# Subtracting the low parts of rotated Q and K on GpSimd instead of VectorE

## The chip, the core and the metric

The kernel runs on one core of a Trainium2 chip. The metric is the device time of one execution in microseconds (us). A core has five engines with an instruction queue each, which run side by side and meet only at semaphores: TensorE (PE in the profile, its weight loads PEld), VectorE (DVE), ScalarE (ACT), GpSimd (POOL) and SyncE (SP), which here only issues DMAs. Each queue is served in the order in which it was written, so an instruction that waits holds everything behind it.

## What is computed

Eight sequences of 512 tokens with 128 features are normalised and go through two layers whose outputs are added to the input: a linear attention with decay (16 heads of 8), and a block of softmax attention (16 query heads of 64, 4 key heads) followed by a mixture of 8 experts. The change touches the softmax attention alone, there the rotary step on Q and K:

```python
cos, sin = _rotary_tables(t, K)
q = q * cos + _neg_half(q) * sin
k = k * cos + _neg_half(k) * sin
scores = jnp.einsum('btghk,bThk->bghtT', qg, k)
scores = jnp.where(mask, scores, -jnp.inf) / np.float32(np.sqrt(K))
p = jax.nn.softmax(scores, axis=-1)
out = jnp.einsum('bghtT,bThv->btghv', p, v).reshape(b, t, HQ * V)
```

## The kernel before

One loop body handles one sequence ("batch"). `body_steps` writes out a list of steps for the 16 query heads, and **every engine walks through this one list in the same order**, doing its part of each step and skipping the others; semaphore counts worked out from the list (`at(...)`) tie the parts together. For each head n the main steps are M (score matmuls on PE, L772 to L774, then the row maximum on DVE into `negm`, L1161), X (exponential on ACT, L1006), D (reciprocal of the row sums on DVE, then its spread into `rden_q` on POOL, L668), S (transposes on PE, L787, copied by ACT, L1018) and V (product with the values, PE L800, scaled on DVE into `oT`, L1174). Around them stand side steps: the linear attention (LP to LY; its elementwise products LK and LO on POOL, L691 and L696, its scans LS on DVE, L1182), the router (LG, G2, G3, PC, P2, P3, RA, RK), the normalisation of the next sequence (LNA to XN), and the projections of Q and K.

There are ten projections per batch, in the order Q0, K0, Q1, Q2, Q3, Q4, K1, Q5, Q6, Q7, each for two heads and 512 tokens (a 128x512 tile). They are made ahead of the heads that use them. One projection goes through these steps, spread over two heads of the list:

- Q or K: PE multiplies; DVE multiplies the result by cosine into `rot` (L1323) and by sine into `r_sin` (L1324).
- SP then issues four DMAs that exchange the halves of `r_sin` into `r_swap` (L555).
- QR or KR: POOL adds, `rot = rot + r_swap` (L661).
- QH or KH: ACT rounds `rot` to the shorter matmul format, `row_h` (L1052).
- QL or KL: DVE subtracts, `row_l = rot - row_h` (L1330), the low part that rounding left out.
- SP issues four (Q, L562 to L565) or eight (K, L574 and L575) DMAs that spread `row_h` and `row_l` to `qs`, or to `kh` and `klo`, which the score matmuls read.

`rot`, `row_h` and `row_l` have two buffers each, taken in turn (`turn_of`), so projection k writes into the buffer of projection k-2. In the list, the low part stands two places behind the rounding:

```python
put(n, at, (kind, rel, i))
put(n, at + 6, (kind + "R", rel, i))
later, rel = (n + 1, rel) if n + 1 < HQ else (0, rel - 1)
put(later, at + 2, (kind + "H", rel, i))
put(later, at + 4, (kind + "L", rel, i))
```

After the eight batches, the experts are run over sorted tokens; no step of the change stands there.

Of the kernel before, what the change touches and what calls it, by code (L numbers as in the profile page):

```python
# [9 lines left out]
ALU = mybir.AluOpType  # L10
# [227 lines left out]
def attention_kernel(nc, x, w_lin, w_lout, w_att, w_out, w_up, w_down, w_router, g1, rows, consts, out):  # L238
    ctx = ExitStack()
    with ctx:  # L240
# [48 lines left out]
        rot = sb("rot", [P, 2, T])  # L289
# [194 lines left out]
        def when(eng, semaphore, value):  # L484

            if value is not None:
                eng.wait_ge(semaphore, value)
# [147 lines left out]
        @block.gpsimd  # L635
        def _(pool):
            nc.gpsimd.memset(half[:, :], -0.5).then_inc(s_half, 1)
            pool.wait_ge(s_half, 1)

            nc.gpsimd.memset(ob_zero[:, :], 0.0).then_inc(s_half, 1)  # L640
            pool.wait_ge(s_half, 2)
            for i in range(NS // SG):
                pool.dma_start(sxv[i].rearrange("p k d -> p k d"),
                               ob_zero[:, :].unsqueeze(1).to_broadcast([P, SG, D])).then_inc(s_zero, 16)
            pool_own = [(s_half, 2)]

            def body(b, which):
                def at(name, kind, rel, i):
                    return order.value(b, which, name, kind, rel, i)


                own = pool_own[0]
                for kind, rel, i in order.steps[which]:
                    if kind in ("QR", "KR"):

                        when(pool, *own)
                        own = (s_rot, at("rot", kind, rel, i))
                        pool.wait_ge(s_ed, at("ed", kind[0], rel, i))
                        pool.wait_ge(*swapped(b, rel, kind[0], i))
                        r = turn_of(kind[0], i)  # L660
                        nc.gpsimd.tensor_tensor(rot[:, r, :], rot[:, r, :], r_swap[:, r, :], ALU.add).then_inc(s_rot, 1)  # L661
                    if kind == "D":

                        pool.wait_ge(s_rden, at("rden", kind, rel, i))
                        pair, a = i // 2, i % 2
                        r, k = before(pair, 1, HQ // 2)
                        when(pool, s_fill, at("fill", "RR", rel + r, k))
                        nc.gpsimd.tensor_copy(rden_q[:, :, a, :],  # L668
                                              rden[:, i % NH, :].unsqueeze(2).to_broadcast([P, NT, HD])).then_inc(s_wr, 1)
                    if kind in ("LR", "ZB"):  # L670

                        when(pool, *own)
                        own = (s_wide, at("wide", kind, rel, i))
                        if kind == "LR":
                            pool.wait_ge(s_beta, at("beta", "BE", rel, 0))
                            when(pool, s_fill, at("fill", "ZR", rel - 1, 0))
                        else:
                            pool.wait_ge(s_ed, at("ed", "ZD", rel, 0))
                            pool.wait_ge(s_fill, at("fill", "LB", rel, 0))
                        if kind == "LR":  # L680
                            dst = wide[:, :, :].rearrange("p n (h d) -> p n h d", h=LH)
                            part = zb[:, 0].unsqueeze(3).to_broadcast([P, NT, LH, LD])
                        else:
                            dst = wide[:, :, :].rearrange("p n (d h) -> p n d h", h=LH)
                            part = rden_l[:, :, :].unsqueeze(2).to_broadcast([P, NT, LD, LH])
                        nc.gpsimd.tensor_copy(dst, part).then_inc(s_wide, 1)
                    if kind == "LK":

                        pool.wait_ge(s_vrep, 16 * (b + 1))
                        pool.wait_ge(s_lphi, at("lphi", "LE", rel, 1))  # L690
                        nc.gpsimd.tensor_tensor(seen[:, i, :], seen[:, i, :], kl, ALU.mult).then_inc(s_kv, 1)  # L691
                    if kind in ("LO", "ZO"):

                        pool.wait_ge(s_scan, at("scan", {"LO": "LS", "ZO": "ZS"}[kind], rel, i))
                        mine = seen[:, i, :] if kind == "LO" else z_w
                        nc.gpsimd.tensor_tensor(mine, mine, ql, ALU.mult).then_inc(s_seen, 1)  # L696
                    if kind in ROOTS:
                        when(pool, *own)
                        own = (s_rstd, at("rstd", kind, rel, i))

                        pool.wait_ge(s_var, at("var", kind, rel, i))
                        a, o = ROOTS[kind]
                        nc.gpsimd.tensor_tensor(st[:, o, :], st[:, a, :], half[:, :], ALU.pow).then_inc(s_rstd, 1)
                pool_own[0] = own

            run_bodies(pool, body)

            pool.wait_ge(s_zero, 16 * (NS // SG))
            pool.wait_ge(s_slot, 1)
            pool.wait_ge(s_xfl, 16)  # L710
            for t in range(B * NT):
                pool.indirect_dma_start(sorted_x[:, :], bass.IndirectOffsetOnAxis(ap=slot[:, t:t + 1], axis=0),  # L712
                                        xf_all[:, t, :], None).then_inc(s_scat, 16)

            pool.wait_ge(s_yst, 16 * (NS // SG))
            for i in range(B):
                if i >= 2:
                    pool.wait_ge(s_fin, i - 1)
                for n in range(NT):
                    t = i * NT + n  # L720
                    pool.indirect_dma_start(yg[i % 2][:, n, :], None, sorted_y[:, :],
                                            bass.IndirectOffsetOnAxis(ap=slot[:, t:t + 1], axis=0))\
                        .then_inc(s_yg[i % 2], 16)
# [380 lines left out]
        def _(dve):  # L1104
# [13 lines left out]
            def body(b, which):  # L1118
                ring = order.ring(b, which)
                def at(name, kind, rel, i):  # L1120
                    return order.value(b, which, name, kind, rel, i)
# [33 lines left out]
                for step in order.steps[which]:  # L1155
# [20 lines left out]
                    if kind in ("LS", "ZS"):  # L1176

                        dve.wait_ge(s_ea, at("ea", "LB", rel, 0))
                        if kind == "LS":
                            dve.wait_ge(s_kv, at("kv", "LK", rel, i))  # L1180
                        mine = seen[:, i, :] if kind == "LS" else z_w
                        v.tensor_tensor_scan(mine, beta_w[:, :], seen[:, i, :] if kind == "LS" else kl, 0.0,  # L1182
                                             ALU.mult, ALU.add).then_inc(s_scan, 1)
                        continue
                    if kind in ("LNA", "LN", "LNR", "LM", "LMR", "XN", "XL", "BL", "BE", "LP", "LA", "LE", "ZD", "CN", "LY", "LYS",
                                "LYM", "LYR", "H1", "H1S", "H1R", "LG", "G2", "G3", "PC", "P2", "P3", "RA", "RK", "RB",
                                "RC", "R2", "Q", "QL", "K", "KL"):
                        dve.wait_ge(*own)
                    if kind == "LNA":

# [124 lines left out]
                    elif kind in ("Q", "K"):  # L1315

                        filled(step)
                        r = turn_of(kind, i)

                        turn, name = before(PROJ.index(f"{kind}{i}"), 2, len(PROJ))  # L1320
                        name = PROJ[name]
                        when(dve, s_rot, at("rot", name[0] + "R", rel + turn, int(name[1])))
                        v.tensor_tensor(rot[:, r, :], bk[:, :], const("cos_s"), ALU.mult)  # L1323
                        v.tensor_tensor(r_sin[:, r, :], bk[:, :], const("sin_s"), ALU.mult)\  # L1324
                            .then_inc(s_ed, 1)
                        own = (s_ed, at("ed", *step))
                    elif kind in ("QL", "KL"):
                        dve.wait_ge(s_hi, at("hi", kind[0] + "H", rel, i))
                        r = turn_of(kind[0], i)
                        v.tensor_tensor(row_l[:, r, :], rot[:, r, :], row_h[:, r, :], ALU.subtract).then_inc(s_low, 1)  # L1330
                        own = (s_low, at("low", *step))
                    elif kind == "LG":

                        filled(step)
                        emptied(v.tensor_tensor(lg[:, 0], bk[:, 0:NT * E].rearrange("p (n e) -> p n e", n=NT),
                                                row("router_b").unsqueeze(1).to_broadcast([P, NT, E]), ALU.add), step)
# [203 lines left out]
```

## Time and profile before

| what | value |
|---|---|
| three timed runs | 1298.07, 1308.27 (median), 1316.02 us |
| the profiled execution | 1306.14 us |
| its span (first to last instruction) | 1304.4 us |
| busy, share of the span: PE | 978.7 us, 75% |
| DVE | 887.4 us, 68% |
| ACT | 631.3 us, 48% |
| POOL | 479.0 us, 37% |

A share is an average over unlike stages. The eight batches fill the span from about 30 to 1090 us, one about every 124 us; then come the sorting and the experts. In the profile a wait is written as the instruction that stood idle, an arrow, and the work that released it.

### The profile page before, as it was taken

Reading aid. Unit: us, or ns where it says so; the run is one execution under the profiler, and the core shown is the slowest. Engines: PE = TensorE matmul, PEld = TensorE weight load, DVE = VectorE, ACT = ScalarE, POOL = GpSimd, SP = SyncE. Lnnn points to the kernel's source line nnn. Section 1 sums busy time; section 2 is a strip of 40 time slices with the busy share of each in tenths; the row PEclk is TensorE's granted clock in tenths of the full one; section 3 lists DMA queues with packets and bytes.
Section 4 is the critical chain, followed back from the end, with each engine's and each line's share of the span. In section 5 each row is a group of like instructions: output and inputs, shape, how many; then the busy total and the mean of one; then the engine's idle time right before and its main releaser. Section 6 shows DMA issues by size and latency. Waiting matters only on the chain. (4 is left out here: it accounts for less than half of the span.)

```text
span 1304.4 us, 20086 instructions
## 1 busy us (share of the span) xinstructions
PE 978.7 (75%) x6258; PEld 716.0 (55%) x6259; DVE 887.4 (68%) x1831; ACT 631.3 (48%) x1769; POOL 479.0 (37%) x472
## 2 busy tenths in 40 slices
PE   1587997799879977998798879888988862078810
PEld 1465676567656756666566656665666642034410
DVE  3479787878888877888787878887977853023312
ACT  1365664456546654665566446644664620033400
POOL 3228424432444244424442344235323512700054
PEclk9989997899979997999799879987998885589965
DMA  6573363236423632463246324632463223111134
GB/s 206 118 154 69 83 144 75 63 82 138 106 49 89 147 89 50 97 142 90 53 96 139 89 49 98 148 80 49 98 148 70 48 76 119 50 41 56 48 94 115
DMA packets 77553, 122.54 MB, mean 94 GB/s; under 512 B 14096, under 2 KB 33808, under 8 KB 76176
## 3 DMA queue, kind: packets, MB, share of 16 engines
q1 hardware_dynamic: 73456, 97.74, 31.4%
q10 hardware_dynamic: 1152, 16.78, 5.9%
q0 software_dynamic: 2848, 6.82, 1.7%
q8 instruction: 49, 0.80, 0.3%
q14 instruction: 48, 0.39, 0.1%
HBM read 34.26 MB, written 15.73 MB: 38 GB/s over the span
## 5 line engine op out<-in xcount | busy, mean ns | idle before, releaser
L1006 ACT ACTIVATE p_area<-bank,negm 128x128 f32<-128x128 f32 (+3 forms) x512 | 270.7, 530 | 159.6 <-DVE negm L1161 157.4
L1018 ACT ACTIVATE pt<-bank 128x384 f32<-128x384 f32 (+1 forms) x384 | 202.5, 528 | 157.2 <-PE bank L787 157.0
L1161 DVE TENSOR_REDUCE negm<-bank 128x1 f32<-128x128 f32 (+3 forms) x512 | 239.7, 481 | 56.3 <-PE bank L774 54.4
L772 PE MATMUL bank<-kh,qs 128*128 128x128 f32 (+3 forms) x512 | 209.5, 409 | 74.4 <-ACT p_area L1006 50.2
L787 PE MATMUL bank<-c_all,p_area 128*128 128x128 f32 x1280 | 220.9, 290 | 0.0
L668 POOL COPY rden_q<-rden 128x256 f32<-128x256 f32 x128 | 70.0, 547 | 371.0 <-DVE rden L1166 371.0
L661 POOL TENSOR_TENSOR rot<-rot,r_swap 128x512 f32<-128x512 f32 x80 | 108.3, 1354 | 195.7 <-DMA r_swap<-r_sin 184.1
L773 PE MATMUL bank<-klo,qs 128*128 128x128 f32 (+3 forms) x512 | 174.2, 340 | 0.0
L800 PE MATMUL bank<-pt,v 128*64 128x512 f32 (+3 forms) x1024 | 165.3, 468 | 8.4 <-DVE eq L1404 8.4
L772 PEld LDWEIGHTS bank<-kh,qs 128*128 128x128 f32 x512 | 104.9, 205 | 101.8 <-ACT p_area L1006 78.9
L787 PEld LDWEIGHTS bank<-c_all,p_area 128*128 128x128 f32 x1280 | 152.0, 153 | 11.3 <-issue 6.9
L800 PEld LDWEIGHTS bank<-pt,v 128*64 128x64 f32 x1024 | 71.9, 145 | 94.7 <-issue 71.7
L774 PE MATMUL bank<-cb 128*128 128x128 bf16 x512 | 123.0, 240 | 0.0
L773 PEld LDWEIGHTS bank<-klo,qs 128*128 128x128 f32 x512 | 105.9, 207 | 3.4
L1006 ACT ACTIVATION_READ_ACCUMULATOR p_area<-bank,negm 128x1 f32 x512 | 104.7, 204 | 0.0
L696 POOL TENSOR_TENSOR lin_area<-lin_area,qk_l 128x512 f32<-128x512 f32 x64 | 94.0, 1469 | 0.0
L691 POOL TENSOR_TENSOR lin_area<-lin_area,qk_l 128x512 f32<-128x512 f32 x64 | 85.8, 1341 | 14.7 <-DVE qk_l L1265 14.7
L774 PEld LDWEIGHTS bank<-cb 128*128 128x128 bf16 x512 | 51.8, 101 | 67.6 <-issue 61.2
L1330 DVE TENSOR_TENSOR row_l<-rot,row_h 128x512 fp32r<-128x512 f32 x80 | 64.3, 803 | 35.9 <-ACT row_h L1052 34.9
L1182 DVE TENSOR_TENSOR_SCAN lin_area<-beta_w,lin_area 128x512 f32<-128x512 f32 x64 | 85.9, 1343 | 0.0
L1052 ACT ACTIVATE row_h<-rot 128x512 fp32r<-128x512 f32 x80 | 50.6, 632 | 67.6 <-POOL rot L661 67.6
L1174 DVE TENSOR_TENSOR oT<-bank,rden_t 128x512 f32<-128x512 f32 x64 | 44.0, 687 | 57.8 <-PE bank L800 57.4
(204 smaller groups left out, 1713.1 us busy)
## 6 DMA issues: line engine op xcount, KB each, us to landing
r_swap<-r_sin SPq DMA_DIRECT2D x320, 64.0 KB, 2.0
qs<-row_h SPq DMA_DIRECT2D x128, 128.0 KB, 2.3
qs<-row_l SPq DMA_DIRECT2D x128, 128.0 KB, 2.4
lin_area<-v_rows ACTq DMA_DIRECT2D x8, 2048.0 KB, 12.8
kh<-row_h SPq DMA_DIRECT2D x64, 128.0 KB, 2.4
klo<-row_l SPq DMA_DIRECT2D x64, 128.0 KB, 2.4
sorted_x<-ob_zero POOLq DMA_DIRECT2D x10, 256.0 KB, 9.5
xt<-sorted_x SPq DMA_DIRECT2D x10, 256.0 KB, 2.8
```

The costliest lines, as they stand in the source:

```text
L661: nc.gpsimd.tensor_tensor(rot[:, r, :], rot[:, r, :], r_swap[:, r, :], ALU.add).then_inc(s_rot, 1)
L691: nc.gpsimd.tensor_tensor(seen[:, i, :], seen[:, i, :], kl, ALU.mult).then_inc(s_kv, 1)
L696: nc.gpsimd.tensor_tensor(mine, mine, ql, ALU.mult).then_inc(s_seen, 1)
L772: nc.tensor.matmul(bk[:, 0:w], tile(qs[:, n % NQ, :], qt), kh[:, n // G, 0:w], start=True, stop=False)
L773: nc.tensor.matmul(bk[:, 0:w], tile(qs[:, n % NQ, :], qt), klo[:, n // G, 0:w], start=False, stop=False)
L774: nc.tensor.matmul(bk[:, w - P:w], ident_b, mask_qk_b, start=False, stop=True).then_inc(s_sc, 1)
L787: last = nc.tensor.transpose(bk[:, o:o + P], prob[:, n % NH, QOFF[qt] + j * P:QOFF[qt] + (j + 1) * P], const("ident"))
L800: last = nc.tensor.matmul(bk[a * HD:(a + 1) * HD, j * P:], v1[:, j * HKV + h, :], pt[:, (2 * i + a) % NH, POFF[j]:POFF[j] + T - P * j], st ...
L1006: nc.scalar.activation(prob[:, n % NH, QOFF[qt]:QOFF[qt] + w], score_bank[scored(b, rel, n, qt)][:, 0:w], ACT.Exp, bias=negm[:, n % NH, qt ...
L1018: nc.scalar.activation(pt[:, n % NH, POFF[js[0]]:POFF[js[0]] + w], turn_bank[(n * 3 + piece) % 2][:, 0:w], ACT.Copy).then_inc(s_p, 1)
L1161: v.tensor_reduce(negm[:, n % NH, qt:qt + 1], score_bank[scored(b, rel, n, qt)][:, 0:(qt + 1) * P], AX.X, ALU.max, negate=True).then_inc(s ...
L1182: v.tensor_tensor_scan(mine, beta_w[:, :], seen[:, i, :] if kind == "LS" else kl, 0.0, ALU.mult, ALU.add).then_inc(s_scan, 1)
```

## The change

POOL, which made the rotated sum, also subtracts: the QL and KL steps leave DVE's queue and enter POOL's at the same place of the common list. POOL waits there for ACT's rounding (`s_hi`), and SP goes on waiting for `s_low`, which POOL now raises. Two waits on DVE change with it. The next writer of a `rot` buffer waits for the subtraction of two projections earlier (it waited for the sum of two projections earlier, and had itself made the subtraction). And the scan ZS of the linear attention, whose input `kl` was until now safe by the chain of DVE's own steps, waits for it by name (`s_lphi`).

```diff
                 for kind, rel, i in order.steps[which]:
+                    if kind in ("QL", "KL"):
+                        pool.wait_ge(s_hi, at("hi", kind[0] + "H", rel, i))
+                        r = turn_of(kind[0], i)
+                        nc.gpsimd.tensor_tensor(row_l[:, r, :], rot[:, r, :], row_h[:, r, :], ALU.subtract).then_inc(s_low, 1)
                     if kind in ("QR", "KR"):
...
                         if kind == "LS":
                             dve.wait_ge(s_kv, at("kv", "LK", rel, i))
+                        else:
+                            dve.wait_ge(s_lphi, at("lphi", "LE", rel, 1))
...
-                                "RC", "R2", "Q", "QL", "K", "KL"):
+                                "RC", "R2", "Q", "K"):
...
-                        when(dve, s_rot, at("rot", name[0] + "R", rel + turn, int(name[1])))
+                        when(dve, s_low, at("low", name[0] + "L", rel + turn, int(name[1])))
...
-                    elif kind in ("QL", "KL"):
-                        dve.wait_ge(s_hi, at("hi", kind[0] + "H", rel, i))
-                        r = turn_of(kind[0], i)
-                        v.tensor_tensor(row_l[:, r, :], rot[:, r, :], row_h[:, r, :], ALU.subtract).then_inc(s_low, 1)
-                        own = (s_low, at("low", *step))
```

POOL's queue before, in the first batch, from the sum of K1 to the products of the linear attention behind Q5 (`rden_q` is step D, `r_a` and `lin_area` with `qk_l` are LK, L691, and LO, L696):

```order
L661 TENSOR_TENSOR rot<-rot,r_swap 128x512
L691 TENSOR_TENSOR lin_area<-lin_area,qk_l 128x512
L668 COPY rden_q<-rden 128x4x64
L691 TENSOR_TENSOR lin_area<-lin_area,qk_l 128x512
L668 COPY rden_q<-rden 128x4x64
L661 TENSOR_TENSOR rot<-rot,r_swap 128x512
L696 TENSOR_TENSOR r_a<-r_a,qk_l 128x512
```

The same stretch of POOL's queue after (lines are now those of the changed kernel: L666 is the sum, L658 the new subtraction, L696 is LK, L701 is LO, L673 is step D):

```order
L666 TENSOR_TENSOR rot<-rot,r_swap 128x512
L696 TENSOR_TENSOR lin_area<-lin_area,qk_l 128x512
L673 COPY rden_q<-rden 128x4x64
L658 TENSOR_TENSOR row_l<-rot,row_h 128x512
L696 TENSOR_TENSOR lin_area<-lin_area,qk_l 128x512
L673 COPY rden_q<-rden 128x4x64
L666 TENSOR_TENSOR rot<-rot,r_swap 128x512
L701 TENSOR_TENSOR r_a<-r_a,qk_l 128x512
```

The subtraction of K1 stands behind the first of the two copies and ahead of the second product LK.

DVE's queue before, in the first batch, from a scan of the linear attention to `xg_l`, the low part of the normalised tokens that the next projections read:

```order
L1182 SCALAR_TENSOR_TENSOR lin_area<-beta_w,lin_area 128x512
L1161 TENSOR_REDUCE negm<-bank 128x1
L1166 RECIPROCAL rden<-den 128x4
L1330 TENSOR_TENSOR row_l<-rot,row_h 128x512
L1161 TENSOR_REDUCE negm<-bank 128x1
L1230 TENSOR_TENSOR xg_l<-sq,xg_h 128x512
```

The same stretch of DVE's queue after (L1189 is the scan, L1166 now the maximum, L1171 the reciprocal, L1237 `xg_l`):

```order
L1189 SCALAR_TENSOR_TENSOR lin_area<-beta_w,lin_area 128x512
L1166 TENSOR_REDUCE negm<-bank 128x1
L1171 RECIPROCAL rden<-den 128x4
L1166 TENSOR_REDUCE negm<-bank 128x1
L1237 TENSOR_TENSOR xg_l<-sq,xg_h 128x512
```

The subtraction between the reciprocal and the second maximum is gone, and nothing else on DVE has moved. In later batches the router's product `xf` (L1413) stands between that maximum and `xg_l`.

## Rows read from the trace of the kernel before

**Rows 1.** The page's first part: busy time, share of the span, instructions.
```profile
PE 978.7 (75%) x6258; PEld 716.0 (55%) x6259; DVE 887.4 (68%) x1831; ACT 631.3 (48%) x1769; POOL 479.0 (37%) x472
```
**Rows 2.** Busy time by stage, one batch: PE, PEld, DVE, ACT, POOL, then clock, DMA.
```profile
532.00:656.00 124.00, 107.25 (x726) 79.77 (x726) 102.58 (x213) 70.89 (x202) 50.98 (x49) 0.92 0.43 97
```
**Rows 3.** Waits of PE, whole span: us in total, times, longest.
```profile
PE bank L772 <- ACT p_area L1006: 50.2, 58, 4.4
PE bank L731 <- DVE xg_l L1230: 26.5, 8, 3.6
PE bank L772 <- DMA klo<-row_l: 22.5, 11, 13.7
...
PE bank L865 <- DVE oT L1174: 17.8, 6, 3.5
...
PE bank L800 <- DVE eq L1404: 8.4, 6, 1.4
```
**Rows 4.** The page's group of the moved line: busy, mean ns | idle before.
```profile
L1330 DVE TENSOR_TENSOR row_l<-rot,row_h 128x512 fp32r<-128x512 f32 x80 | 64.3, 803 | 35.9 <-ACT row_h L1052 34.9
```
**Rows 5.** Instructions on the tile rot: ns min/median/max, first and last start.
```profile
L661 POOL TENSOR_TENSOR rot<-rot,r_swap x80: 1259/1274/2247, 32.5 to 1021.9; 128x512 f32<-128x512 f32 x80
...
L1330 DVE TENSOR_TENSOR row_l<-rot,row_h x80: 655/693/1806, 34.5 to 1027.1; 128x512 fp32r<-128x512 f32 x80
```
**Rows 6.** Timelines of DVE and of POOL, the router's step RA: start, us.
```profile
497.72 0.17 DVE L1397 TENSOR_TENSOR tk<-tk 128x8 f32<-128x8 f32 x1
497.93 1.22 DVE L1398 TENSOR_TENSOR tk<-tk 128x8 f32<-128x8 f32 x1
...
497.85 1.28 POOL L661 TENSOR_TENSOR rot<-rot,r_swap 128x512 f32<-128x512 f32 x1
```
**Rows 7.** Timelines of ACT, POOL, DVE and PE around K1's low part.
```profile
591.55 0.69 ACT L1052 ACTIVATE row_h<-rot 128x512 fp32r<-128x512 f32 x1
...
591.97 0.40 POOL L668 COPY rden_q<-rden 128x256 f32<-128x256 f32 x1
...
592.76 0.90 DVE L1342 TENSOR_TENSOR eq<-lg,mx 128x32 f32<-128x32 f32 x1
...
594.59 0.69 DVE L1330 TENSOR_TENSOR row_l<-rot,row_h 128x512 fp32r<-128x512 f32 x1
...
602.18 0.30 PE L772 MATMUL bank<-kh,qs 128*128 128x128 f32 x1 [1.30 <-DMA klo<-row_l]
```
**Rows 8.** Timelines of POOL, DVE and PE around K0's low part.
```profile
536.85 0.85 POOL L668 COPY rden_q<-rden 128x256 f32<-128x256 f32 x1
...
537.48 0.77 DVE L1330 TENSOR_TENSOR row_l<-rot,row_h 128x512 fp32r<-128x512 f32 x1
...
545.15 0.30 PE L772 MATMUL bank<-kh,qs 128*128 128x128 f32 x1 [0.26 <-DMA klo<-row_l]
```
**Rows 9.** Timelines of DVE and POOL around Q6's and Q7's low parts.
```profile
631.66 0.69 DVE L1330 TENSOR_TENSOR row_l<-rot,row_h 128x512 fp32r<-128x512 f32 x1
...
632.74 0.18 DVE L1404 TENSOR_TENSOR eq<-bank,pick 128x32 f32<-128x32 f32 x1
...
640.74 0.77 POOL L668 COPY rden_q<-rden 128x256 f32<-128x256 f32 x1 [3.72 <-DVE rden L1166]
...
640.59 0.66 DVE L1330 TENSOR_TENSOR row_l<-rot,row_h 128x512 fp32r<-128x512 f32 x1
...
641.63 1.65 DVE L1413 TENSOR_TENSOR xf<-xf,tk 128x512 f32<-128x512 f32 x1
643.72 1.23 DVE L1230 TENSOR_TENSOR xg_l<-sq,xg_h 128x512 fp32r<-128x512 f32 x1 [0.44 <-DVE xf L1413]
```
**Rows 10.** Timelines of ACT and DVE in the first filling of the pipeline.
```profile
36.77 0.63 ACT L1052 ACTIVATE row_h<-rot 128x512 fp32r<-128x512 f32 x1 [2.34 <-POOL rot L661]
...
37.50 0.69 DVE L1330 TENSOR_TENSOR row_l<-rot,row_h 128x512 fp32r<-128x512 f32 x1 [2.27 <-ACT row_h L1052]
```

## The prediction

> **What bounds the kernel now.** I began with the busy times. Over the span no engine is full: PE 75%, DVE 68%, POOL 37% [rows 1]. The table by stage tells more. In a batch of 124 us PE is busy for 107.3 us, DVE for 102.6 and POOL for 51.0 [rows 2]. So two engines are nearly full and bound each other, PE a little more than DVE, while POOL has room for more than ten further operations. A microsecond taken off DVE is therefore worth a microsecond at the end only where PE stands still for DVE.
>
> The waits of PE say where that is [rows 3]. It waits for exponentials (50.2 us, which themselves wait for DVE's row maxima), for `xg_l` (26.5 us), for the DMAs that bring K's low part (22.5 us, of which 13.7 are the first filling, so 8.8 us in ten later waits), for DVE's `oT` (17.8 us) and for `eq` (8.4 us). The subtraction that moves stands directly on one of these paths, the DMAs of K, and as one instruction among several on three others. I then followed those places in the timelines.
>
> **The change part by part.**
>
> *What DVE gets back.* Eighty subtractions of 803 ns in the mean, 64.3 us busy, 8.0 us per batch [rows 4]. The median is 693 ns and the least 655 [rows 5]: some 0.15 us of the mean, 80 x 0.148 = 11.8 us, were waiting inside the instruction.
>
> *What POOL takes on.* The trace shows no POOL operation that reads or writes the shorter matmul format, so its price is bounded. From below, a copy with one input took 0.40 us [rows 7]; from above, the longest sum of this shape took 2.25 us. I take the median of the sum, 1.27 us, since shape and number of inputs are the same [rows 5]. That is 80 x 1.27 = 102 us, about 12.7 us per batch on an engine with 73 us free. The work itself costs nothing while that cover lasts; if it were gone, the steps D and the products LK and LO would come late.
>
> GpSimd is the slower engine for this: 1274 ns beside 693, a factor of 1.84 [rows 5]. The Trainium skill (GPSIMD Engine Reference, section Engine selection) says the same as a rule: elementwise work on a tile belongs on VectorE, two-input operations being about twice as slow on GpSimd. It speaks against this change. By it alone each of the 80 rows would come 0.58 us later and, if all were on the path, the sum would be 46 us longer; by the rows only the places below count.
>
> *What holds what back.* A DVE operation of 128x8 elements normally took 0.17 us; the next one, just alike, took 1.22 us, because it began 0.08 us after POOL had begun a sum, and it ended when the sum did [rows 6]. So one POOL operation can hold a DVE operation with two inputs in the SBUF for its whole length: a loss of 1.05 us. That is the cost on DVE of each new POOL operation, between 0 (nothing with two such inputs arrives) and 1.27 us. I take 0.3 us: the arrival must fall into the 1.27 us, most of DVE's work in a batch (maxima, cosine and sine) reads the PSUM, and on the average arrival half is already over. 80 x 0.3 = 24 us come back of the 64.3, so DVE is relieved by 40 us, 5 us per batch.
>
> *The waits that the change adds.* POOL waits for ACT's rounding, and behind that wait stand D, LK, LO and the next sum. In the queue D always precedes the subtraction, and D comes from DVE after the exponentials; at K1 D ended at 592.37 and the rounding at 592.24 [rows 7], so POOL arrives when the rounding is there. DVE's new wait at `rot` is for the subtraction two projections back; with ten projections in 124 us that is 25 us ago, against a delay of 1 or 2 us. I cost both at nothing. The named wait of ZS is for an operation that DVE ended some steps before: nothing.
>
> Now the places, each by its own rows.
>
> *K1.* ACT ended the rounding at 592.24, but DVE came to the subtraction only at 594.59 and ended at 595.28, behind the router's LG. PE later waited 1.30 us for these rows [rows 7]. POOL is free after D, at 592.37, so it ends at about 592.4 + 1.27 = 593.7, 1.6 us sooner. That covers the wait of 1.30. Over the run the ten later waits hold 8.8 us [rows 3]; K0's share is 7 x 0.26 = 1.8 [rows 8]; so **-7.0 us**. There is a price: the subtraction now runs while LG runs. Its `eq` took 0.90 behind LK [rows 7], where one of the same size took 0.18 [rows 9]; behind the subtraction and then LK, two operations are held, 1.2 us more, less the 0.69 us of the subtraction that is gone, +0.5 per batch on DVE. PE is then not short of DVE for long; I let half of it through: **+2 us**.
>
> *K0.* Here POOL's D ended at 537.70 and DVE's subtraction at 538.25 [rows 8]. POOL cannot begin before 537.7, and ends at 539.0: 0.77 us later. PE already waits 0.26 us for these rows [rows 8], and SP sends them in eight DMAs ahead of the exchange for Q1, so everything behind shifts: 7 x 0.77 = **+5.4 us**.
>
> *Q6 and `eq`.* The subtraction at 631.66 is followed by a maximum and by `eq`, for which PE waits [rows 9]. Without it `eq` comes 0.6 us sooner (a little less than its 0.69, since neighbours overlap), and the waits are 1.4 us each in six batches, enough room: 6 x 0.6 = **-3.7 us**.
>
> *Q7 and `xg_l`.* The subtraction at 640.59 delays `xf` and `xg_l` by 0.6 us, and it made POOL's copy take 0.77 instead of 0.40; `xf` (1.65) and `xg_l` (1.23) are themselves held by LO and LK [rows 9]. POOL's new subtraction goes in between. If `xf` gets in ahead of it, `xg_l` is done some 1.2 us sooner; if not, 0.15 later. I take the middle, 0.5: 7 x 0.5 = **-3.5 us**.
>
> *Q5 and `oT`.* DVE saves its subtraction at the start of the router's P2, and the longer row of POOL operations takes most of it back: 0.3 in six waits [rows 3], **-1.8 us**.
>
> *The first filling.* with nothing beside it, each engine waits for the one before. The subtraction at 37.50 becomes 0.58 longer [rows 10], and K0's sum now stands behind Q0's subtraction on POOL, between 0 and 0.58 more; I take half: **+0.9 us**.
>
> The other five rows of a batch become ready about 0.1 to 2.4 us later, by the same reckoning, and their heads come one and a half heads, some 12 us, later still: nothing.
>
> Sum: -7.0 + 2 + 5.4 - 3.7 - 3.5 - 1.8 + 0.9 = -7.7 us. The profiled execution took 1306.14 us, 2.1 under the median of 1308.27; 1306.14 - 7.7 gives **1298 us**. A difference under 2%, 26 us, is about what runs of this kernel, which scatter over 18 us, can tell from none; the limits are 1282 and 1334.
>
> **The rivals.**
>
> *VectorE sets the pace.* If PE's waits for exponentials are in truth waits for DVE all along, the whole net relief comes through: 1306 - 40 = 1266, and with no losses to POOL 1242. For it speaks that 50.2 us of PE's waits run over the maxima [rows 3]; against it that PE is busy for 107 of 124 us and DVE has 21 us of its own idle time per batch [rows 2].
>
> *POOL holds VectorE back: slower.* One mechanism, at the router and the linear attention, where DVE runs small operations with two SBUF inputs and POOL operations back to back. If each new subtraction costs DVE what the sum did at RA, 1.05 us [rows 6], it loses 84 us and has gained 64.3: 20 us on the wrong side, 2.5 per batch; with the 5.4 of K0, the 0.9 and some 4 for rows that wait in the same row of POOL operations, 1306 + 30 = 1336. It decides from 64.3 / 80 = 0.80 us per subtraction upward. For it: the operations at RA and LG. Against: `xf` and `xg_l` alternate with POOL rather than wait for all of it [rows 9]. The rule behind it is in the Trainium skill (SBUF — State Buffer, section Who interferes with whom): VectorE with two SBUF inputs and a GpSimd operation that reads the SBUF exclude each other for a whole instruction. The 1.22 us of [rows 6] agrees.
>
> *Rows late.* POOL comes to the subtraction later than DVE at most places, SP's queue passes the delay on to the next exchange, and ACT waits for that sum: if K0's 0.77 happens at two or three places of a batch, 8 x 1.7 = 14 us: 1320. Against: only behind K0's and K1's eight DMAs does SP hold an exchange back.
>
> *Nothing moves.* DVE's idle time simply grows, since the subtraction fills gaps that something else sets; the gains and losses cancel: 1306.
>
> **How the numbers follow.** Forecast 0.42; nothing moves 0.22; rows late 0.14; VectorE sets the pace 0.12; POOL holds VectorE back 0.10. The range goes from 1276, the edge of the first rival with a third of its relief lost again, to 1328, over the late rows and the lower half of the held ones; with a POOL price near 2.25 instead of 1.27, K0 alone would add 7 us, which is inside. Faster by over 2%: 0.12. Slower by over 2%: 0.6 of the held case and a little of the late one, 0.08. Within: 0.80.
>
> **What would show it.** Right: DVE's busy time down by about 40 us, POOL's up by about 100, the new subtraction at 1.27 us; PE's wait for `klo` at K1 gone and at K0 near 1 us; the waits for `eq` about 0.8 us. Wrong: a subtraction of 2 us; router operations of 1.2 us in many more places; POOL waiting for ACT's rounding; PE's waits for exponentials down by tens of us, or up.

## The result, and the profile after

The changed kernel took 1322.77 us in the median (1319.16 to 1327.5) beside 1308.27 for the kernel before. The ratio is **1.015, with a 95% interval of 1.0118 to 1.0182**: slower by 1.5%, where 0.6% faster was forecast. The profiled execution took 1324.8 us, its span is 1323.0. Each ratio in this document is taken against executions of the kernel before in the same series and leaves out executions more than 1.5% above the fastest of their kernel, so runs are compared by their ratios.

The page's first part, of the changed kernel (lines up to [rows 1]):

```profile
PE 989.8 (75%) x6258; PEld 722.4 (55%) x6259; DVE 839.2 (63%) x1751; ACT 628.2 (47%) x1769; POOL 566.2 (43%) x552
```

DVE lost 48 us of work and POOL gained 87 (forecast: about 40 and 100), and still the span is 18.6 us longer. The table by stage of one full batch, which now takes 131.9 us (columns as in [rows 2]):

```profile
559.60:691.50 131.90, 112.73 (x738) 83.64 (x737) 99.76 (x207) 72.96 (x209) 61.35 (x59) 0.90 0.41 93
```

The 124 us given for a batch before are too short: the stretch of [rows 2] holds 726 matmul instructions of PE, and the batch here 738. From the router's step G3 of one batch to that of the next it took 126.7 to 132.8 us in the kernel before, 129.1 in the mean of six, and 130.7 to 133.1 in the changed one, 131.9 in the mean. So a batch became 2.7 us longer, and not 8.

The waits of PE over the span of the changed kernel (columns as in [rows 3]; L777 is the score matmul, L905 the first matmul of the router's step PC, L736 a projection, L805 the product with the values):

```profile
PE bank L777 <- ACT p_area L1011: 71.6, 60, 5.9
...
PE bank L905 <- DVE carry L1359: 34.1, 8, 4.4
...
PE bank L736 <- DVE xg_l L1237: 22.2, 8, 3.2
PE bank L777 <- DMA klo<-row_l: 17.1, 4, 14.5
...
PE bank L805 <- DVE eq L1406: 4.1, 6, 0.7
```

Beside [rows 3], the waits for `klo`, `xg_l` and `eq` fell by 4 to 5 us each, the way that was forecast. The wait of 17.8 us for `oT` (L865 before) is not in the list any more. Two rose. PE waited 21 us more for exponentials, and 21 us more for `carry`, the last result of the router's step G3 (five small dependent operations on DVE that count tokens per expert; `carry`, `oh` and `ohc` are its tiles). The wait for `carry` in the kernel before was this line of the same view:

```profile
PE bank L900 <- DVE carry L1357: 13.3, 7, 4.3
```

So I looked at G3. Timelines of DVE, POOL and PE, one batch of the changed kernel (start, duration; L666 is the sum for Q5, L701 and L696 are products of the linear attention):

```profile
616.47 1.16 DVE L1355 COPY ohc<-carry 128x16 f32<-128x16 f32 x1
617.54 0.16 DVE L1356 TENSOR_TENSOR ohc<-carry,oh 128x16 f32<-128x16 f32 x1
617.74 2.35 DVE L1358 TENSOR_TENSOR ohc<-ohc,oh 128x16 f32<-128x16 f32 x2
620.12 1.19 DVE L1359 TENSOR_TENSOR carry<-ohc,oh 128x16 f32<-128x16 f32 x1
...
616.32 1.27 POOL L666 TENSOR_TENSOR rot<-rot,r_swap 128x512 f32<-128x512 f32 x1 [1.88 <-DMA r_swap<-r_sin]
617.55 1.28 POOL L701 TENSOR_TENSOR r_a<-r_a,qk_l 128x512 f32<-128x512 f32 x1
618.80 1.25 POOL L701 TENSOR_TENSOR lin_area<-lin_area,qk_l 128x512 f32<-128x512 f32 x1
620.02 1.25 POOL L696 TENSOR_TENSOR lin_area<-lin_area,qk_l 128x512 f32<-128x512 f32 x1
...
621.46 0.58 PE L905 MATMUL bank<-oh,c_all 128*128 128x16 f32 x2 [4.36 <-DVE carry L1359]
```

The same batch of the kernel before, timelines of DVE and POOL:

```profile
603.47 0.16 DVE L1353 COPY ohc<-carry 128x16 f32<-128x16 f32 x1
603.54 0.17 DVE L1354 TENSOR_TENSOR ohc<-carry,oh 128x16 f32<-128x16 f32 x1
603.74 0.39 DVE L1356 TENSOR_TENSOR ohc<-ohc,oh 128x16 f32<-128x16 f32 x2
604.16 0.17 DVE L1357 TENSOR_TENSOR carry<-ohc,oh 128x16 f32<-128x16 f32 x1
...
604.41 2.20 POOL L661 TENSOR_TENSOR rot<-rot,r_swap 128x512 f32<-128x512 f32 x1 [2.96 <-DMA r_swap<-r_sin]
```

Before, G3 took 0.87 us and was done when POOL's sum for Q5 began, 0.94 us after G3's start. After, the sum begins 0.15 us ahead of G3, three further POOL operations follow without a pause, and four of G3's five operations end only when a POOL operation ends: 4.84 us. PE waits 4.36. No row of G3 waits for a semaphore, and still its operations end with POOL's: that engines meet only at semaphores, as is said at the start, does not hold for DVE and POOL here. This is a race with a margin of about 1 us. Seven of the eight G3 have such a sum near them. In the profiled execution before, G3 lost 2 of the 7; in the changed kernel all 7.

One of the two that were lost before, timelines of DVE and POOL:

```profile
216.94 1.12 DVE L1353 COPY ohc<-carry 128x16 f32<-128x16 f32 x1
...
216.76 1.27 POOL L661 TENSOR_TENSOR rot<-rot,r_swap 128x512 f32<-128x512 f32 x1 [1.84 <-DMA r_swap<-r_sin]
```

The wait has a second price. The table by stage around it, changed kernel:

```profile
616.00:621.00 5.00, 0.98 (x7) 0.61 (x5) 4.90 (x7) 2.61 (x8) 4.68 (x4) 0.94 0.00 0
621.00:632.00 11.00, 10.54 (x46) 7.46 (x47) 6.20 (x19) 2.98 (x9) 4.36 (x5) 0.56 0.22 48
```

After 5 us in which PE was busy for 0.98, the granted clock is 0.56 for 11 us, so mostly the lower of the two levels (1.2 and 2.4 GHz). The batch shown is one of two like it: in the 11 us from G3's end the clock is 0.57 and 0.58 in these two and 0.69 or 0.70 in the other five. Sixteen products with the values (V) took 3.61 us in the batch shown.

Why does the sum come sooner? Timelines of POOL, DVE and SP around K1's low part, changed kernel (beside [rows 7]; L1331 is Q5's sine product):

```profile
605.05 1.29 POOL L658 TENSOR_TENSOR row_l<-rot,row_h 128x512 fp32r<-128x512 f32 x1
...
605.48 0.90 DVE L1344 TENSOR_TENSOR eq<-lg,mx 128x32 f32<-128x32 f32 x1
606.42 1.19 DVE L1345 TENSOR_TENSOR eq<-eq,c_all 128x32 f32<-128x32 f32 x1
...
611.58 0.68 DVE L1331 TENSOR_TENSOR r_sin<-bank,c_all 128x512 f32<-128x512 f32 x1
...
606.37 0.46 SPq L574 DMA_DIRECT2D kh<-row_h  x1
...
612.29 2.44 SPq L555 DMA_DIRECT2D r_swap<-r_sin  x4
```

The same in the kernel before, timelines of DVE and SP (L1324 is Q5's sine product, L575 the last of K1's eight DMAs):

```profile
598.58 0.68 DVE L1324 TENSOR_TENSOR r_sin<-bank,c_all 128x512 f32<-128x512 f32 x1
...
599.67 0.60 SPq L575 DMA_DIRECT2D klo<-row_l  x1
600.32 2.49 SPq L555 DMA_DIRECT2D r_swap<-r_sin  x4
```

POOL ended K1's subtraction while LG ran, as forecast. SP therefore sent K1's eight DMAs sooner, and was free when Q5's sine product was ready (it ended at 612.26, the exchange went at 612.29). Before, SP had sent Q5's exchange about 1 us late, behind those DMAs (599.26 and 600.32). One microsecond less there carried Q5's sum from behind G3 to just ahead of it.

### The profile page after: what moved, and what is told of

Same layout as the page of the kernel before. It is cut to its first block and busy times, and to the rows that moved or that the text cites. A ratio compares the mean times of both kernels' runs of the same rounds, so it can differ in the third digit from the quotient of the medians.

```text
span 1323.0 us, 20014 instructions
## 1 busy us (share of the span) xinstructions
PE 989.8 (75%) x6258; PEld 722.4 (55%) x6259; DVE 839.2 (63%) x1751; ACT 628.2 (47%) x1769; POOL 566.2 (43%) x552
## 5 line engine op out<-in xcount | busy, mean ns | idle before, releaser
L1166 DVE TENSOR_REDUCE negm<-bank 128x1 f32<-128x128 f32 (+3 forms) x512 | 240.3, 481 | 112.0 <-PE bank L779 110.2
L777 PE MATMUL bank<-kh,qs 128*128 128x128 f32 (+3 forms) x512 | 211.5, 413 | 90.2 <-ACT p_area L1011 71.6
L673 POOL COPY rden_q<-rden 128x256 f32<-128x256 f32 x128 | 60.2, 470 | 342.6 <-DVE rden L1171 342.3
L666 POOL TENSOR_TENSOR rot<-rot,r_swap 128x512 f32<-128x512 f32 x80 | 107.4, 1342 | 166.5 <-DMA r_swap<-r_sin 148.6
L805 PE MATMUL bank<-pt,v 128*64 128x512 f32 (+3 forms) x1024 | 171.1, 481 | 4.1 <-DVE eq L1406 4.1
L777 PEld LDWEIGHTS bank<-kh,qs 128*128 128x128 f32 x512 | 105.0, 205 | 117.9 <-ACT p_area L1011 94.8
L805 PEld LDWEIGHTS bank<-pt,v 128*64 128x64 f32 x1024 | 73.7, 149 | 94.2 <-issue 75.8
L658 POOL TENSOR_TENSOR row_l<-rot,row_h 128x512 fp32r<-128x512 f32 x80 | 106.5, 1331 | 7.4 <-ACT row_h L1057 7.3
L696 POOL TENSOR_TENSOR lin_area<-lin_area,qk_l 128x512 f32<-128x512 f32 x64 | 87.8, 1372 | 7.5 <-DVE qk_l L1272 7.5
L701 POOL TENSOR_TENSOR lin_area<-lin_area,qk_l 128x512 f32<-128x512 f32 x64 | 89.9, 1405 | 0.0
L1189 DVE TENSOR_TENSOR_SCAN lin_area<-beta_w,lin_area 128x512 f32<-128x512 f32 x64 | 81.7, 1277 | 0.2 <-POOL lin_area L696 0.2
## 6 DMA issues: line engine op xcount, KB each, us to landing
lin_area<-v_rows ACTq DMA_DIRECT2D x8, 2048.0 KB, 13.2
```

Of the source, the lines that this page charges most:

```text
L658: nc.gpsimd.tensor_tensor(row_l[:, r, :], rot[:, r, :], row_h[:, r, :], ALU.subtract).then_inc(s_low, 1)
L777: nc.tensor.matmul(bk[:, 0:w], tile(qs[:, n % NQ, :], qt), kh[:, n // G, 0:w], start=True, stop=False)
L805: last = nc.tensor.matmul(bk[a * HD:(a + 1) * HD, j * P:], v1[:, j * HKV + h, :], pt[:, (2 * i + a) % NH, POFF[j]:POFF[j] + T - P * j], st ...
L1166: v.tensor_reduce(negm[:, n % NH, qt:qt + 1], score_bank[scored(b, rel, n, qt)][:, 0:(qt + 1) * P], AX.X, ALU.max, negate=True).then_inc(s ...
```

## The experiments

Two theories stood against each other. **A**: K1's low part, sooner on POOL, brings Q5's sum onto G3. **B**: rows of the other projections come late and delay the exponentials. **C** was the general loss to POOL's operations. A mixed kernel needs a second semaphore, `s_lowd`, for the low parts that DVE keeps; SP and the next writer of `rot` wait for whichever applies.

**K1 alone back on DVE.** `DLOW` names the low parts that DVE makes. The changed condition below stands in POOL's part of the kernel, the last line in DVE's.

```diff
+        DLOW = ('KL1',)
...
-                    if kind in ("QL", "KL"):
+                    if kind in ("QL", "KL") and f"{kind}{i}" not in DLOW:
...
+                    elif f"{kind}{i}" in DLOW:
```

> All low parts on POOL but K1's, which DVE makes as before. Theory A (K1's low part comes 1.6 us sooner on POOL, so Q5's exchange and sum come sooner, and POOL's run of sum, ZO, LO and LK lands on the router's step G3, whose small operations are held): G3's wait of PE (34.1 us after, 13.3 before) falls back to 10 to 18 us, and the time to 1300 to 1310. Theory B (the rows of the other projections come late on POOL, and exponentials with them): PE's wait for exponentials stays near 70 us and the time at 1318 to 1326. Theory C (the loss is POOL's lock on DVE everywhere): 1317 to 1325, a tenth better than the changed kernel.

Measured: 1302.19 us, ratio 0.9976 (0.9941 to 1.0011). One subtraction of ten undone takes away all the loss. In the profiled execution G3 wins all seven races; from the view of the tile `ohc`, its copy and who waited for it:

```profile
L1365 DVE COPY ohc<-carry x8: 165/165/174, 217.5 to 1067.6; 128x16 f32<-128x16 f32 x8
...
  PE bank L909: 4.9, 7
```

**K1 alone on POOL.** The same kernel with `DLOW` holding the other nine.

> K1's low part alone on POOL, the other nine on DVE. Theory A: PE's wait behind G3 rises to 25 to 35 us and the time to 1318 to 1328, as with the whole change. Theories B and C: 1302 to 1312, since nine tenths of the change are undone; PE's wait for K's low part falls by 5 to 7 us.

Measured: 1329.29 us, ratio 1.0181 (1.0155 to 1.0206): the whole loss and a little more. Waits of PE:

```profile
PE bank L909 <- DVE carry L1369: 34.2, 8, 4.4
...
PE bank L781 <- DMA klo<-row_l: 18.1, 7, 13.7
```

B and C fall: nine tenths of the change are undone here. What is not told apart is whether POOL's subtraction costs by the time it gives to Q5's sum, or by occupying POOL during LG.

**G3 earlier, in the changed kernel and in the kernel before.**

```diff
-    put(6, 1, ("G3", -1, 0))
+    put(5, 5, ("G3", -1, 0))
```

> The changed kernel with the router's step G3 written earlier in the list, at place 5 of the head before instead of place 1, so that it stands ahead of Q5's sum on POOL. Theory A: G3's small operations take 0.2 us each again, PE's wait behind them falls from 34 to under 12 us, and the time to 1295 to 1308. Theories B and C: the wait may fall but the time stays within 1315 to 1325.

> The kernel before with the same earlier G3, as a control of the last run. Theory A: little to gain here, since PE waits 13.3 us behind G3: 1296 to 1308. If it gained as much as the changed kernel does (over 15 us), the earlier place would be good by itself and say nothing on the change.

Measured: the changed kernel 1307.90 us, ratio 1.0005 (0.9984 to 1.0026); the kernel before 1300.57, ratio 0.996 (0.9934 to 0.9987). The edit takes 1.45% off the changed kernel and 0.4% off the other, which lost 2 races of 7 in its profile. In the changed kernel only the last of G3's five operations still meets the sum (waits of PE, then the tile view):

```profile
PE bank L870 <- DVE oT L1179: 28.1, 7, 4.5
...
PE bank L905 <- DVE carry L1359: 8.4, 8, 3.9
...
L1358 DVE TENSOR_TENSOR ohc<-ohc,oh x16: 174/174/176, 221.2 to 1078.6; 128x16 f32<-128x16 f32 x16
...
L1359 DVE TENSOR_TENSOR carry<-ohc,oh x8: 174/1220/1260, 221.7 to 1078.8; 128x16 f32<-128x16 f32 x8
```

**K1 alone on POOL, Q5's exchange held.** This leaves POOL's subtraction where it is and takes away only the earlier time.

```diff
                         sp.wait_ge(s_ed, at("ed", kind, rel, i))
+                        if (kind, i) == ("Q", 5):
+                            sp.wait_ge(s_scan, at("scan", "LS", rel, 0))
```

> K1's low part alone on POOL, which cost 1.8%, but SP now sends Q5's exchange only when the first scan LS of the batch is done, about when it was sent in the kernel before. Theory A1 (what costs is the time of Q5's sum against G3): the sum comes behind G3 again, G3's operations take 0.17 us, PE's wait behind them falls from 34 to 10 to 15 us, and the time to 1300 to 1312. Theory A2 (what costs is that the subtraction itself occupies POOL and holds the router's step LG): the time stays at 1322 to 1332.

Measured: 1299.73 us, ratio 0.9984 (0.995 to 1.0019), against 1.0181 without the wait. **A wait added to SP takes 2% off, some 26 us.** The sum now begins 1.18 to 1.24 us after G3 in all seven batches. Waits of PE, then the tile view:

```profile
PE bank L783 <- DMA klo<-row_l: 16.8, 6, 13.7
...
PE bank L911 <- DVE carry L1371: 6.6, 8, 3.9
...
L1370 DVE TENSOR_TENSOR ohc<-ohc,oh x16: 174/175/177, 219.8 to 1070.0; 128x16 f32<-128x16 f32 x16
```

So it is the time of the sum, not the place of the subtraction.

**K0's term**: K0 alone on POOL, and both K on DVE with Q on POOL.

> K0's low part alone on POOL. The prediction's term: its rows come 0.77 us later in 7 batches, +5.4 us: 1308 to 1313 beside 1305 for the kernel before. The rival, that PE has slack there: 1303 to 1307.

> Only the eight low parts of Q on POOL, K0 and K1 on DVE. If K0 costs 5.4 us, this is that much under the run with K1 alone on DVE (1302): 1295 to 1299, and the forecast's gains at eq, xg_l and oT show. If the relief of DVE is worth nothing: 1301 to 1307.

Measured: K0 alone on POOL 1309.61 us, ratio 1.0029 (0.9993 to 1.0065); both K on DVE 1300.0, ratio 0.9963 (0.9926 to 0.9999). Both lean the forecast way, by 4 and 2 us, and neither settles it: the first interval contains 1, the second overlaps that of K1 alone on DVE. The second one's profile still has PE waiting 17.6 us for `carry`, in three lost races, and so has the first one's (17.3 us, three), so the margin shifts with every edit.

**Both K on DVE, G3 earlier.**

> The same with G3 written earlier, the candidate for a version that beats both kernels. If the two add: 4 us under the run before it, 1290 to 1296. If G3 is out of POOL's way there already: the same as the run before it.

Measured: 1299.38 us, ratio 0.9952 (0.9919 to 0.9985). The two do not add: it is not told apart from the run without the earlier G3. In the profiled executions that one loses three whole races, and this one two, each in its last link alone; at the 3.5 us a race worked out below, more than 0.6 us between the medians was to be expected. Unless other executions lost fewer, the price of a race is shown where all seven are lost, and not for each one.

**The whole change with Q5's exchange held**, and the same with K0 on DVE.

> The whole change, all ten low parts on POOL, with that one wait of SP ahead of Q5's exchange. If the time of Q5's sum is all that the change loses by, this comes back to 1296 to 1306, beside 1323 for the change and 1305 for the kernel before. If the other nine subtractions on POOL cost something of their own once K1's is mended: 1308 to 1318.

> The same with K0's low part back on DVE, the best that the runs so far point to: K0's cost (some 4 us) away, K1's rows early, Q5's sum behind G3: 1292 to 1300, under both kernels. If K0 is worth nothing here: as the run before it.

Measured: 1299.18 us, ratio 0.9967 (0.9938 to 0.9996), and 1295.88 us, ratio **0.9929 (0.9898 to 0.9959)**, the lowest median found, and below both kernels. One wait turns the change from 1.5% slower into 0.3% faster. Part of that is races which the kernel before loses too: the kernel before with the exchange held was not run, and from the kernel before with G3 earlier (0.996, 0.9934 to 0.9987) neither version is told apart. Of the whole change with the wait: the page's first part, waits of PE, then V and the table by stage just behind G3:

```profile
PE 974.3 (75%) x6258; PEld 711.0 (54%) x6259; DVE 844.5 (65%) x1751; ACT 629.3 (48%) x1769; POOL 569.1 (44%) x552
...
PE bank L779 <- ACT p_area L1013: 69.3, 58, 5.8
...
PE bank L872 <- DVE oT L1181: 23.8, 6, 4.0
...
PE bank L907 <- DVE carry L1361: 6.6, 8, 3.9
...
616.08 2.37 PE L807 MATMUL bank<-pt,v 128*64 128x512 f32 x16
...
612.40:623.40 11.00, 7.06 (x50) 4.82 (x49) 9.80 (x17) 3.63 (x12) 9.62 (x8) 0.99 0.21 47
```

The wait for exponentials is as long as in the changed kernel (69.3 and 71.6), and the time is 24 us less. That finishes theory B. The clock behind G3 is 0.99 instead of 0.56, and V takes 2.37 us instead of 3.61.

This pair also shows where the price of the lost races ends up. The profiled executions span 1323.0 and 1305.0 us. PE's waits in the view, all added, differ by 3 us only (274.1 and 271.1): with the exchange held, 27.5 us less behind G3 stand beside 23.8 us for `oT` later in the batch, a wait that the changed kernel does not have. PE's busy time differs by 15.5 us (989.8 and 974.3) for the same 6258 instructions, at a mean granted clock of 0.872 and 0.887; busy time times clock is the same within 0.2%. So most of the 18 us is work of PE that took longer, and not waiting. With K1 alone on POOL, without and with the wait of SP, the spans differ by 28.6 us, the waits by 13.2 and PE's busy time by 16.0.

## Why the prediction was wrong, point by point

**The step that failed is K1, "-7.0 us".** K1 alone on POOL was priced at -7.0 + 2 us and measured +24 (0.0181 x 1305). As a wait the gain came: beyond the first filling, PE's waits for `klo` fell from 8.8 us to 17.1 - 14.5 = 2.6. As time it was not seen: with no race lost in the profile, K1 alone on POOL gives 0.9984, and no low part on POOL, with G3 earlier, 0.996. And I stopped at PE. The prediction says of K0 that SP's eight DMAs shift "everything behind", and does not ask the same of K1 with the sign turned: SP sends Q5's exchange sooner, POOL's sum runs sooner, and I did not look for what DVE does at that moment. The row was in the trace: in two batches before, G3's copy took 1.12 and 1.13 us beside a sum. With the changed kernel and the one with K1 alone on POOL against the same kernels with the exchange held, the lost races cost (1.015 - 0.9967) x 1306 = 24 us and (1.0181 - 0.9984) x 1305 = 26 us, 3.4 to 3.7 us for each of seven batches.

**"POOL holds VectorE back" had the right mechanism in the wrong form.** I priced it as an average of 0.3 us per new operation, with a break-even at 0.80, as if DVE's time counted evenly. As an average the price was about right: with the exchange held DVE was busy for 844.5 us; 887.4, less 64.3 for the moved subtractions and 7.9 for the two races lost before (4.8 instead of 0.87 us each), is 815.2, so 29 us came back, 0.37 per subtraction (an estimate from two profiled executions). What cost were operations that were there before, four in a row, moved onto one dependent chain for which PE waits. Two of the prediction's own signs of being wrong came with it: router operations of 1.2 us in more places, and longer waits for exponentials.

**The sum of the other terms.** The single waits did as forecast: `eq` -4.3 (forecast -3.7), `xg_l` -4.3 (-3.5), the first filling 13.7 to 14.5, so +0.8 (+0.9); POOL's subtraction took 1272 ns in the median (1.27); at LG two operations were held (0.90 and 1.19 us). POOL waited 7.3 us in all for ACT's rounding, cost at nothing. The term for `oT` (-1.8) can't be read in the changed kernel, where that wait is gone; with the exchange held it is +6.0. K0's three pairs (alone beside the kernel before; K1 or both K on DVE; the exchange held, with K0 on either engine) lean the forecast way by 4, 2 and 5 us (+5.4) without settling it. Yet they don't add up to a gain: with no race lost in either profile, all low parts on POOL give 0.9967 and all on DVE, with G3 earlier, 0.996. The waits that PE was spared came back as 19 us more of waits for exponentials and 6 more for `oT`. DVE's relief of 43 us (887.4 to 844.5 busy with the exchange held) bought nothing that can be told from none. "VectorE sets the pace", which put 40 us or more on that relief, is thereby refuted, and "nothing moves" is what the change does apart from the race, as far as the intervals tell. The batch of 124 us, from which the prediction takes POOL's free time, is too short by 5 us; no term of the sum hangs on it.

**Open.** Why 19 us of wait moved to the exponentials and 6 to `oT` was not followed up. Nor were the races of the unprofiled runs counted. That the kernel before scatters over 25 us (1297 to 1322 in one series) because it loses a varying number of them is not shown, and can hardly be all: the profiled execution with K0 alone on POOL lost three races, some 11 us, and took 1323.92 us, 24 above the fastest of its series.

## What to carry to other kernels

When a step comes sooner, follow it as far as one that comes later: each queue behind it moves, and between VectorE and GpSimd, which held each other back here, the question is what runs on the other side at the new time. A chain of small dependent VectorE operations is a bad thing to lay beside a row of long GpSimd operations: four links of five each waited for the end of one. Price such a wait by what PE does behind it too, since the lower clock cost more here than the waiting. One wait that pins the order of the two was worth 24 us, and 43 us of work taken off VectorE nothing that could be told.

## What the hardware showed that I had not expected

- G3's copy has a single input in the SBUF, and was held like the operations with two: 1.16 us instead of 0.16. The Trainium skill (SBUF — State Buffer, section Who interferes with whom) lists `copy` among the operations that can take the shared ports; these rows agree.
- Where one POOL operation followed another, few DVE operations got through. At the end of the sum two links did, the held copy and the one behind it (617.54, 0.16 us); the next link, 0.04 us later (617.70 to 617.74), found the next POOL operation running, and at each of the other three ends one link got through. Five links took 4.8 us instead of 0.87, in all seven batches.
- After 5 us with 0.98 us of work on PE the granted clock stood at 0.56 over the next 11 us; after a wait of 0.39 us in the same place it was 0.99. Over all seven batches, in the 11 us from G3's end, it was 0.57 to 0.70 with the races lost, and with the exchange held 0.99 or 1.00 in six and 0.84 in one.
